# FP4 gated block of a two-layer decoder: three stages around it made into one

## Chip, cores and metric

One core of a Trainium2 chip. The metric is the device time of one execution in microseconds (us); lower is better. PE is TensorE, DVE is VectorE, ACT is ScalarE, POOL is GpSimd, SP is SyncE.

## What is computed

Two layers, each of cross attention and a feed forward, on x of 2 x 512 tokens by 256 and a context of 2 x 1024. The stages that the change touches, cut from the reference:

```python
# _L0_xattn_ref, its end: x is the norm after self attention (H = 16 heads, D = 256, F = 1024)
inter = jax.nn.gelu(x @ fi_w + fi_b, approximate=False)
x = _self_output(inter, x, fo_w, fo_b, fo_g, fo_be)    # norm(inter @ fo_w + fo_b + x) * fo_g + fo_be
# outside: x = x + tanh(g_xattn[0]) * that; then the FP4 feed forward (I = 704)
def fp4_linear(x, w):
    xq = fp4_quant_dequant(x)      # blocks of 16: scale = max|x| / 6, round to the FP4 grid, times scale
    wq = fp4_quant_dequant(w)
    return jnp.einsum('bsk,nk->bsn', xq, wq)
gate = fp4_linear(x, w_gate)
y = fp4_linear(x, w_up)
h = jax.nn.silu(gate) * y
return fp4_linear(h, w_down)
x = x + jnp.tanh(g_ffn[0]) * _L0_ffn_ref(_layernorm(x, axis=-1), ...)
# later, layer 1: attention with 8 heads of 64, then a mixture of 8 experts, top 4, and a shared one
```

## The kernel before

Tokens are eight tiles of 128 (TT = 8), 256 wide (D). Products run in f16 with each operand split into a high and a low half, three terms a product (`three_terms`). The program is a chain of blocks; in a block each engine runs a queue of its own, written out by hand, with waits on semaphores (`Signal`), and the next block starts when all engines are done.

Four blocks in a row matter here. `feed_forward_gelu` computes the GELU product in 16 groups on all eight PSUM banks; POOL adds the bias fo_b to z, the residual, beside it. `token_stage` with `down_weights` then does the fo product tile by tile, 24 matmuls each: DVE adds z to the product (`add_residual`), takes mean and variance, ACT the square root, DVE scales, adds the bias, and adds the gated result to `res`; PE turns the weights of the down product in between (`TurnedWeights`, 12 groups), ACT copies them.

`gate_up` normalises res (ACT, into z), quantises it in four items of two tiles (DVE `scale` and `round_up`, ACT `magnitude`, POOL `settle`, which ends in two instructions), splits it (ACT `high`, POOL `low`), turns it on PE and copies it back on ACT; then, tile by tile, gate and up products (`multiply`, 704 columns each in halves of 352), SiLU on ACT, the product with up on DVE, and the same quantisation, split and turn for h, eight items more. Item n of `turn` stands ahead of `multiply(n)` on PE, POOL runs `settle(n)` and then `low(n - 1)`, DVE `scale(n)` and then `round_up(n - 1)`. `norm_and_turn` is a `token_stage` for the down product: 18 matmuls a tile, DVE adds the gated product to res, takes the norm and splits the turned result for the next projection.

Far later `sparse_mixture` starts with routing: `rank_experts`, the first product of tile 0, and `place_tokens`, all on DVE and all ahead of the loop over tiles, whose first DVE step is `hidden_low(0)`; PE fills a table of slots in steps 2 to 4 (`table_step`), after POOL's `spread_tokens` and DVE's `hit_lanes`, and rows are gathered by it.

## Time and profile before

| | |
|---|---|
| median of 3 runs | 1246.93 us (1242.14 to 1249.97) |
| the profiled execution | 1241.83 us, its span 1240.1 us |
| PE busy | 1072.5 us (86% of the span) |
| DVE busy | 855.3 us (69%) |
| ACT busy | 619.7 us (50%) |
| POOL busy | 491.9 us (40%) |

Times inside the trace count from the start of the span. PEclk is the granted clock of PE as a share of full speed, 1.00 for 2.4 GHz and 0.50 for 1.2 GHz; in a stretch with both it is their mean. A releaser in brackets behind a row names what ended the idle time ahead of it.

### The profile page before, as it was taken

The numbers are of one execution on the slowest core, as the hardware profiler recorded it, in microseconds if no ns is written. First come the engines' busy times: TensorE is split into PE (matmuls) and PEld (weight loads), VectorE is DVE, ScalarE is ACT, GpSimd is POOL, SyncE is SP. The second block draws the span as 40 slices with busy tenths as digits, with TensorE's granted clock in tenths as the row PEclk, the third lists the DMA queues.
The fourth block names the chain that finished last, engine by engine and source line by source line (L and its number), as shares of the span: only waits on it lengthen the run. The fifth ranks groups of instructions, "written<-read, shape, count | busy, mean of one in ns | idle before, by whom it ended". The sixth has DMA issues, their size and how long they took to land. (4 is left out here: it accounts for less than half of the span.)

```text
span 1240.1 us, 24189 instructions
## 1 busy us (share of the span) xinstructions
PE 1072.5 (86%) x8434; PEld 612.0 (49%) x8434; DVE 855.3 (69%) x1604; ACT 619.7 (50%) x945; POOL 491.9 (40%) x434
## 2 busy tenths in 40 slices
PE   3889999987699996946658989999878999999995
PEld 1513333343223333534444457777645666666664
DVE  5799999826767737787645579999886456644442
ACT  4228888862155664425433478888631244433321
POOL 7179999000481000005540048885002134444432
PEclk9969999996689997977868999999988999999998
DMA  6541111001611100000002425554010244422223
GB/s 209 187 145 57 47 45 55 27 10 34 190 35 47 43 20 1 1 1 1 1 1 68 170 82 160 168 150 122 2 34 18 69 101 111 97 44 39 44 39 60
DMA packets 55871, 84.75 MB, mean 68 GB/s; under 512 B 10256, under 2 KB 37904, under 8 KB 55504
## 3 DMA queue, kind: packets, MB, share of 16 engines
q1 hardware_dynamic: 43280, 54.36, 14.2%
q0 software_dynamic: 12496, 29.10, 10.2%
q8 instruction: 63, 1.03, 0.3%
q14 instruction: 32, 0.26, 0.1%
HBM read 55.40 MB, written 22.71 MB: 63 GB/s over the span
## 5 line engine op out<-in xcount | busy, mean ns | idle before, releaser
L1564 DVE TENSOR_REDUCE part_max<-psum 128x1 f32<-128x512 f32 x256 | 160.8, 684 | 9.9 <-PE psum L1443 6.7
L1538 ACT ACTIVATE probs<-psum,mask_bias 128x1024 f32<-128x1024 f32 x128 | 141.6, 1113 | 38.8 <-PE psum L1452 38.2
L2653 POOL DMA_INDIRECT sums_dram<-weighted_rows,rows_of x39 | 61.8, 1586 | 151.9 <-DVE weighted_rows L2864 145.0
L1153 DVE TENSOR_REDUCE neg_max<-psum 128x1 f32<-128x512 f32 x128 | 84.3, 688 | 29.3 <-PE psum L1035 25.2
L1443 PE MATMUL psum<-k_stacks,q_stacks 49*128 49x512 f16 x256 | 90.5, 412 | 3.9 <-DVE part_max L1564 2.6
L1452 PE MATMUL psum<-q_stacks,k_stacks 50*128 50x512 f16 x256 | 92.1, 395 | 1.5 <-ACT probs L1538 1.2
L2789 ACT ACTIVATE hidden_hi<-psum 128x640 f16<-128x640 f32 x47 | 33.1, 704 | 120.4 <-PE psum L2707 120.4
L2851 DVE TENSOR_TENSOR prod<-psum,silu 128x682 f32<-128x682 f32 x47 | 40.8, 868 | 65.5 <-ACT silu L2807 65.5
L1804 ACT ACTIVATE xt_hi<-psum 128x512 f16<-128x512 f32 x128 | 70.3, 595 | 29.1 <-PE psum L1766 28.9
L190 PE MATMUL psum<-experts,slot_x_hi 128*128 x234 | 83.1, 355 | 2.0 <-issue 1.9
L1475 PE MATMUL psum<-probs,v_buf 128*32 128x256 f32 x1024 | 82.9, 396 | 1.1 <-ACT probs L1538 0.6
L191 PE MATMUL psum<-experts,slot_x_hi 128*128 x234 | 83.0, 355 | 0.0
L192 PE MATMUL psum<-experts,slot_x_lo 128*128 x234 | 82.9, 354 | 0.0
L1812 DVE SCALAR_TENSOR_TENSOR xt_lo<-psum,xt_hi 128x512 f16<-128x512 f32 x128 | 81.8, 680 | 1.1 <-ACT xt_hi L1804 1.1
L1819 DVE TENSOR_REDUCE neg_max<-psum 128x1 f32<-128x1024 f32 x64 | 78.1, 1222 | 4.6 <-PE psum L1754 2.6
L2807 ACT ACTIVATE silu<-psum 128x682 f32<-128x682 f32 x47 | 34.8, 740 | 83.5 <-PE psum L192 83.5
L1124 ACT ACTIVATE probs<-psum 128x1024 f32<-128x1024 f32 x64 | 61.9, 1015 | 24.8 <-PE psum L1052 24.8
L1794 ACT ACTIVATE ffn_weights<-psum,neg_max 128x1024 f32<-128x1024 f32 x64 | 71.5, 1116 | 1.1 <-DVE neg_max L1819 1.1
L2833 DVE TENSOR_TENSOR hidden_lo<-psum,hidden_hi 128x640 f16<-128x640 f32 x47 | 38.8, 825 | 47.4 <-ACT hidden_tails L2791 47.4
L190 PE MATMUL psum<-experts,hidden_hi 128*128 (+1 forms) x235 | 64.8, 276 | 6.9 <-DVE hidden_tails L2836 6.9
L1766 PE MATMUL psum<-ident,ffn_weights 128*128 128x128 f32 x512 | 68.5, 275 | 2.0 <-DVE xt_lo L1812 0.9
L1766 PEld LDWEIGHTS psum<-ident,ffn_weights 128*128 128x128 f32 x512 | 58.2, 140 | 20.2 <-issue 9.2
(457 smaller groups left out, 2941.7 us busy)
## 6 DMA issues: line engine op xcount, KB each, us to landing
z<-in_moe POOLq DMA_DIRECT2D x18, 512.0 KB, 4.1
z<-in_moe SPq DMA_DIRECT2D x9, 512.0 KB, 3.5
k_scr<-k_t_hi SPq DMA_DIRECT2D x16, 256.0 KB, 2.1
v_buf<-values SPq DMA_DIRECT2D x16, 256.0 KB, 2.4
k_buf<-k_scr SPq DMA_DIRECT2D x32, 128.0 KB, 3.1
k_scr<-k_t_lo SPq DMA_DIRECT2D x12, 256.0 KB, 2.4
k_stacks<-k_scr SPq DMA_DIRECT2D x32, 96.0 KB
z<-in_moe POOLq DMA_DIRECT2D x6, 468.0 KB, 3.8
```

Of the source, the lines that this page charges most:

```text
L190: pe.matmul(out, w_hi, x_hi, start=first, stop=False)
L191: pe.matmul(out, w_hi, x_lo, start=False, stop=False)
L192: return pe.matmul(out, w_lo, x_hi, start=False, stop=last)
L1153: dve.tensor_reduce(neg_max[:, r % 2, h, t:t + 1], candidate_bank(h), AX.X, ALU.max, negate=True).then_inc(m.maxed.sem, 1)
L1443: pe.matmul(candidate_bank(v, h), q_buf[rows, r % bufs, t * P:(t + 1) * P], k_buf[rows, r % bufs, c * BANK:(c + 1) * BANK], start=True, st ...
L1452: ins = pe.matmul(score_banks(u)[:, h, :], k_buf[rows, r % bufs, j * P:(j + 1) * P], q_buf[rows, r % bufs, :], start=True, stop=True)
L1475: ins = pe.matmul(m.psum[at:at + V_COLS, 6, cols], v_buf[:, r % 2, h, j - 1 + odd, :], probs[:, (k - 1 + odd) % 4, h, cols], start=j == 1 ...
L1538: act.activation(probs[:, u % 4, :, :], score_banks(u), ACT.Exp, bias=bias, scale=scale).then_inc(m.probs.sem, 1)
L1564: dve.tensor_reduce(part_max[:, r % 2, h, t, c:c + 1], candidate_bank(v, h), AX.X, ALU.max).then_inc(m.maxed.sem, 1)
L1766: ins = pe.transpose(turn_bank(u, h)[:, j * P:(j + 1) * P], probs[:, u % 2, h * BANK + j * P:h * BANK + (j + 1) * P], ident)
L1812: dve.scalar_tensor_tensor(pt_lo[:, u % 2, h * 4:(h + 1) * 4, :], turn_bank(u, h).rearrange("p (j q) -> p j q", q=P), PROBS_FACTOR, pt_hi[ ...
L1819: dve.tensor_reduce(neg_max[:, u % 4:u % 4 + 1], m.psum[:, (u % 2) * 2:(u % 2) * 2 + halves, :], AX.XY, ALU.max, negate=True).then_inc(m.m ...
```

## The change

The fo product with its norm, `gate_up` and the down product with its norm become one block, `feed_forward`, whose queues are written out by hand. The residual z of the fo norm is added on PE, by an f32 matmul of z with the identity ahead of the 24 product matmuls, into a ring of three PSUM slots (`fo_view`). Its statistics are taken from PSUM; ACT normalises (`fo_normalise`), POOL multiplies by the gain (`weigh`), DVE adds to res and takes the next statistics (`keep`). For that the gain and bias are multiplied by the gate beforehand and the bias is added to all of res on POOL, beside the GELU product (`prepare_residuals`). Gate and up share bank 1 and are computed in pieces of 512 and 192 columns; the down product of tile t - 4 follows `multiply(t)` on PE; turned halves go through a ring of three banks with a signal for each half; POOL lowers an item right after it settles it. h is kept in the buffer of the GELU result. In the mixture `place_tokens` is cut in three: `place_experts` in the old place, the rest behind the products of tiles 1 and 2, and the table is filled one step later.

```diff
-    def __init__(self, m, ident, groups, per_tile):
+    def __init__(self, m, ident, groups, per_tile, bank=6):
         self.m, self.ident, self.groups, self.per_tile = m, ident, groups, per_tile
+        self.bank = bank
     def view(self, i):
-        return self.m.psum[:, 6 + i % 2, 0:D].bitcast(F16)
+        return self.m.psum[:, self.bank + i % 2, 0:D].bitcast(F16)
...
-def gate_up(m, tmp, ident, res, z, x, wg, wu, h_t):
...
+def feed_forward(m, ident, ident16, res, z, x, fo, gain, wg, wu, wd, h_t, turned_weights, down_gain):
...
+    lag = 4
...
+        gate_out, up_out = flat[:, 0:FFN_H], flat[:, 3 * BANK - FFN_H:3 * BANK]
+        rest = FFN_H - BANK
+        def fo_view(t):
+            return m.psum[:, (2, 3, 7)[t % 3], 0:D]
+        def down_view(t):
+            return m.psum[:, (3, 7)[t % 2], 0:D]
+        def x_view(t):
+            return m.psum[:, t % 3, 0:D]
...
+            def first_product(t):
+                if t >= 3:
+                    pe.wait_ge(m.fo_normed.sem, m.fo_normed.at(t - 2))
+                pe.matmul(fo_view(t), ident, z[:, t, :], start=True, stop=False)
+                rows = slice(t * P, (t + 1) * P)
+                for k in range(len(fo.rows)):
+                    ins = three_terms(pe, fo_view(t), fo.x[0][:, k, rows], fo.x[1][:, k, rows],
+                                      fo.w[0][:, k, :], fo.w[1][:, k, :], False, k == len(fo.rows) - 1)
+                ins.then_inc(m.fo_made.sem, 1)
...
+                pe.wait_ge(m.copied.sem, m.copied.at(2 * (t // 2 + 1)))
+                if t >= 1:
+                    pe.wait_ge(m.silued.sem, m.silued.at(t))
+                columns(gate_out[:, 0:BANK], wg, t, 0, BANK)
+                if t >= 1:
+                    pe.wait_ge(m.evacuated.sem, m.evacuated.at(t))
+                else:
+                    pe.wait_ge(m.fo_normed.sem, m.fo_normed.at(TT - 1))
+                columns(gate_out[:, BANK:FFN_H], wg, t, BANK, FFN_H).then_inc(m.gate_made.sem, 1)
+                columns(up_out[:, rest:FFN_H], wu, t, rest, FFN_H)
+                pe.wait_ge(m.silued.sem, m.silued.at(t + 1))
+                columns(up_out[:, 0:rest], wu, t, 0, rest).then_inc(m.up_made.sem, 1)
...
+            for t in range(TT):
+                first_product(t)
+                turned_weights.turn(pe, t)
+            turn(0)
+            multiply(0)
+            turn(1)
+            multiply(1)
+            multiply(2)
+            turn(2)
+            multiply(3)
+            turn(3)
+            turn(pairs)
+            for t in range(lag, TT):
+                multiply(t)
+                turn(pairs + t - 3)
+                last_product(t - lag)
+            turn(pairs + 5)
+            last_product(4)
+            turn_normed(0)
+            turn_normed(1)
+            turn(pairs + 6)
+            last_product(5)
+            turn_normed(2)
+            turn_normed(3)
+            last_product(6)
+            turn(pairs + 7)
+            turn_normed(4)
+            last_product(7)
+            for t in range(5, TT):
+                turn_normed(t)
...
+            def fo_normalise(t):
+                act.wait_ge(m.fo_centred.sem, m.fo_centred.at(t // 2 + 1))
+                act.activation(z[:, t, :], fo_view(t), ACT.Identity, bias=fo_norm.shift[:, t:t + 1],
+                               scale=fo_norm.rstd[:, t:t + 1]).then_inc(m.fo_normed.sem, 1)
...
+            turned_weights.copy(act, 0)
+            turned_weights.copy(act, 1)
+            fo_deviation(0)
+            fo_normalise(0)
+            fo_normalise(1)
+            turned_weights.copy(act, 2)
+            in_deviation(0)
+            turned_weights.copy(act, 3)
             normalise(0)
+            fo_deviation(1)
+            fo_normalise(2)
+            fo_normalise(3)
+            magnitude(0)
+            turned_weights.copy(act, 4)
+            in_deviation(1)
+            fo_deviation(2)
+            turned_weights.copy(act, 5)
             normalise(1)
-            magnitude(0)
-            normalise(2)
+            fo_normalise(4)
+            fo_normalise(5)
             magnitude(1)
             high(0)
+            in_deviation(2)
+            copy(0)
+            fo_deviation(3)
+            normalise(2)
+            fo_normalise(6)
+            fo_normalise(7)
+            high(1)
+            magnitude(2)
+            in_deviation(3)
+            silu(0)
+            copy(1)
             normalise(3)
-            magnitude(2)
-            copy(0)
-            high(1)
-            silu(0)
+            silu(1)
+            high(2)
             magnitude(3)
-            copy(1)
-            high(2)
-            for t in range(TT):
+            magnitude(pairs)
+            for t in range(1, TT):
                 if t + 1 < TT:
                     silu(t + 1)
+                high(pairs + t - 2)
+                copy(t + 1 if t < 3 else pairs + t - 3)
                 magnitude(pairs + t)
-                high(pairs + t - 1)
-                copy(pairs + t - 2)
+            high(items - 2)
+            copy(items - 3)
+            out_deviation(1, (0, 1, 2, 3))
+            out_normalise(1, (0, 1))
             high(items - 1)
+            out_high(0)
+            out_high(1)
             copy(items - 2)
+            out_normalise(1, (2, 3))
+            out_high(2)
+            out_high(3)
+            out_deviation(2, (4, 5))
+            out_normalise(2, (4, 5))
             copy(items - 1)
+            out_high(4)
+            out_deviation(3, (6,))
+            out_normalise(3, (6,))
+            out_high(5)
+            out_high(6)
+            out_deviation(4, (7,))
+            out_normalise(4, (7,))
+            out_high(7)
...
+            def first_sum(t):
+                dve.wait_ge(m.fo_made.sem, m.fo_made.at(t + 1))
+                step(dve, measure(fo_norm, t, fo_view(t)))
+                if t % 2:
+                    steady(fo_norm, m.fo_variance, (t - 1, t))
...
+            def keep(t):
+                dve.wait_ge(m.fo_weighted.sem, m.fo_weighted.at(t + 1))
+                step(dve, dve.tensor_tensor(res[:, t, :], z[:, t, :], res[:, t, :], ALU.add))
+                step(dve, measure(in_norm, t, res[:, t, :]))
+                if t % 2:
+                    steady(in_norm, m.variance, (t - 1, t))
...
+            first_sum(0)
+            first_sum(1)
+            first_sum(2)
+            fo_centre(0)
+            first_sum(3)
+            keep(0)
+            keep(1)
+            in_centre(0)
+            fo_centre(1)
+            first_sum(4)
             scale(0)
-            centre(1)
-            for n in range(1, items):
-                scale(n)
-                round_up(n - 1)
+            keep(2)
+            keep(3)
+            first_sum(5)
+            in_centre(1)
+            round_up(0)
+            fo_centre(2)
+            scale(1)
+            first_sum(6)
+            keep(4)
+            keep(5)
+            first_sum(7)
+            in_centre(2)
+            round_up(1)
+            fo_centre(3)
+            scale(2)
+            keep(6)
+            keep(7)
+            round_up(2)
+            in_centre(3)
+            multiply_up(0)
+            scale(3)
+            scale(pairs)
+            round_up(3)
+            for t in range(1, TT):
+                multiply_up(t)
+                scale(pairs + t)
+                round_up(pairs + t - 1)
+                if lag <= t < TT - 1:
+                    last_sum(t - lag)
             round_up(items - 1)
+            last_sum(3)
+            out_steady((0, 1, 2, 3))
+            last_sum(4)
+            out_centre(1, (0, 1, 2, 3))
+            out_low(0)
+            out_low(1)
+            last_sum(5)
+            out_steady((4, 5))
+            out_low(2)
+            out_low(3)
+            out_centre(2, (4, 5))
+            last_sum(6)
+            out_steady((6,))
+            out_low(4)
+            out_centre(3, (6,))
+            last_sum(7)
+            out_steady((7,))
+            out_low(5)
+            out_centre(4, (7,))
+            out_low(6)
+            out_low(7)
...
+            def weigh(t):
+                pool.wait_ge(m.fo_normed.sem, m.fo_normed.at(t + 1))
+                pool.tensor_tensor(z[:, t, :], z[:, t, :], gain, ALU.mult).then_inc(m.fo_weighted.sem, 1)
...
+            for t in range(4):
+                weigh(t)
             settle(0)
+            weigh(4)
+            weigh(5)
             low(0)
             settle(1)
-            for n in range(2, items):
+            weigh(6)
+            weigh(7)
+            low(1)
+            settle(2)
+            low(2)
+            settle(3)
+            low(3)
+            for n in range(pairs, items):
                 settle(n)
-                low(n - 1)
-            low(items - 1)
-    m.products.close(2 * TT)
-    for signal in (m.variance, m.deviation, m.ready):
-        signal.close(2)
-    m.act_ready.close(pairs)
-    for signal in (m.silued, m.evacuated):
+                low(n)
...
-    table_step = {2: range(0, 3), 3: range(3, 6), 4: range(6, TT)}
+    table_step = {3: range(0, 3), 4: range(3, 6), 5: range(6, TT)}
...
+                    if s == 1:
+                        place_tokens(dve)
+                    if s == 2:
+                        describe_slots(dve)
...
+            def prepare_residuals(pool):
+                add_bias(m, pool, z[:, :, :], f["fo_b"][:, :], 0)
+                for name in ("fo_g", "fo_be"):
+                    m.pchain.step(pool, pool.tensor_tensor(f[name][:, :], f[name][:, :],
+                                                           tanh_g[:, 0:1].to_broadcast([P, D]), ALU.mult))
+                add_bias(m, pool, res[:, :, :], f["fo_be"][:, :], 0)
+            feed_forward_gelu(m, fi, x_views, hid, f["fi_b"], 8, prepare_residuals)
             down_weights = TurnedWeights(m, ident16[:, :],
-                                         list(turn_groups(wd, [P] * KC, FFN_ROWS, wd_t)), 2)
-            token_stage(m, tmp, z, z, Product(fo, hid, [P] * 8, D, add_residual),
-                        f["fo_g"][:, :], f["fo_be"][:, :], lambda dve, t: gated(0)(dve, t, z[:, t, :]),
-                        weights=down_weights)
-            down_weights.close()
+                                         list(turn_groups(wd, [P] * KC, FFN_ROWS, wd_t)), 2, 0)
+            feed_forward(m, ident[:, :], ident16[:, :], res, z, x_views, Product(fo, hid, [P] * 8, D, None),
+                         f["fo_g"][:, :], wg_t, wu_t, wd_t, tuple(v[:, 0:6, :] for v in hid), down_weights,
+                         tanh_g[:, 2:3])
         s_l0.close()
         s_heads = ExitStack()
         result = sb("heads_out2", [P, QT, B * 8, 64], F32, s_wide, "right")
         values = sb("values2", [P, B, 8, NCTX // P, 129], F16, s_heads, "right")
         operands = WideOperands(m, lambda name, shape, dt: sb(name + "2", shape, dt, s_heads, "right"),
                                 q2_scr, k2_scr, NCTX, 64)
-        with ExitStack() as scope:
-            h_t = pair_of("hid_t", [P, 6, T], scope)
-            gate_up(m, tmp, ident16[:, :], res, z, x_views, wg_t, wu_t, h_t)
-            norm_and_turn(product=Product(wd_t, h_t, FFN_ROWS, D, gated(2)))
```

## Rows read from the trace of the kernel before

**Rows 1.** Busy by stage: us, PE, PEld, DVE, ACT, POOL, PEclk, DMA, GB/s.

```profile
493.00:517.50 24.50, 22.47 (x96) 9.69 (x96) 18.60 (x32) 12.28 (x17) 4.50 (x1) 0.93 0.00 1
517.50:545.50 28.00, 22.68 (x216) 20.00 (x216) 21.30 (x64) 6.18 (x21) 0.00 (x0) 0.97 0.00 1
545.50:640.00 94.50, 47.84 (x321) 30.82 (x322) 62.85 (x114) 44.62 (x68) 48.90 (x37) 0.73 0.00 1
640.00:664.40 24.40, 21.46 (x160) 15.16 (x160) 16.68 (x56) 5.89 (x17) 0.00 (x0) 0.92 0.00 1
916.50:952.50 36.00, 29.96 (x224) 19.20 (x225) 25.99 (x70) 8.33 (x13) 8.83 (x8) 0.82 0.03 8
```

**Rows 2.** Waits, 545 to 642: us in total, times, longest us.

```profile
PEld psum L2152 <- POOL ffn_split L2336: 26.4, 8, 5.5
```

**Rows 3.** Timeline, GELU stage, POOL and DVE: start us, us, instruction [idle before].

```profile
493.02 4.50 POOL L215 TENSOR_TENSOR z<-z,L_xattn_fo_b 128x2048 f32<-128x2048 f32 x1 [116.01 <-POOLq L250]
496.51 1.30 DVE L1984 CAST gelu_hi<-gelu_out 128x512 f16<-128x512 f32 x1 [3.87 <-ACT gelu_out L1976]
...
514.97 0.43 DVE L1984 CAST gelu_hi<-gelu_out 128x512 f16<-128x512 f32 x1
...
516.27 0.43 DVE L1984 CAST gelu_hi<-gelu_out 128x512 f16<-128x512 f32 x1
516.73 0.69 DVE L1985 TENSOR_TENSOR gelu_lo<-gelu_out,gelu_hi 128x512 f16<-128x512 f32 x1
```

**Rows 4.** Timeline of the FP4 part, DVE and POOL.

```profile
583.29 0.89 DVE L2287 TENSOR_TENSOR ffn_hid<-psum,ffn_hid 128x704 f32<-128x704 f32 x1 [4.02 <-PE psum L192]
...
587.90 0.88 DVE L2287 TENSOR_TENSOR ffn_hid<-psum,ffn_hid 128x704 f32<-128x704 f32 x1
588.06 1.52 POOL L2327 TENSOR_TENSOR ffn_hid<-ffn_hid,ffn_grid 128x704 f32<-128x704 f32 x1 [4.61 <-DVE ffn_hid L2309]
...
589.65 1.39 POOL L2328 TENSOR_TENSOR ffn_hid<-ffn_hid,ffn_amax 128x704 f32<-128x704 f32 x1
589.73 1.34 DVE L2297 TENSOR_SCALAR ffn_inv<-ffn_amax 128x44 f32<-128x44 f32 x1
...
628.16 1.62 POOL L2336 TENSOR_TENSOR ffn_split<-ffn_hid,ffn_split 128x704 f16<-128x704 f32 x1
628.44 2.09 DVE L2309 TENSOR_TENSOR ffn_hid<-ffn_hid,ffn_grid 128x704 f32<-128x704 f32 x1
```

**Rows 5.** Timeline of DVE, landmarks.

```profile
520.63 0.42 DVE L2945 TENSOR_TENSOR z<-psum,z 128x256 f32<-128x256 f32 x1 [3.21 <-PE psum L192]
...
526.31 0.42 DVE L2945 TENSOR_TENSOR z<-psum,z 128x256 f32<-128x256 f32 x1
...
573.68 0.88 DVE L2287 TENSOR_TENSOR ffn_hid<-psum,ffn_hid 128x704 f32<-128x704 f32 x1
...
663.92 0.42 DVE L322 TENSOR_TENSOR xt_lo<-psum,xt_hi 128x256 f16<-128x256 f32 x1 [0.42 <-ACT xt_hi L296]
```

**Rows 6.** Busy time of two neighbouring stretches of the FP4 part, columns as above.

```profile
587.70:592.50 4.80, 0.00 (x0) 0.00 (x0) 4.66 (x7) 0.79 (x1) 4.37 (x3) 0.93 0.01 2
592.50:595.30 2.80, 2.73 (x18) 2.03 (x19) 1.99 (x4) 1.24 (x2) 0.70 (x2) 0.50 0.02 6
```

**Rows 7.** Timeline of ACT, the load of the SiLU table and its first use.

```profile
564.40 1.28 ACT L2225 ACT_TABLE_LOAD   x1
...
566.81 0.76 ACT L2225 ACTIVATE ffn_hid<-psum 128x704 f32<-128x704 f32 x1 [1.12 <-PE psum L192]
```

**Rows 8.** Timeline of the start of the mixture, DVE, POOL and PE.

```profile
927.91 0.41 DVE L2545 TENSOR_TENSOR is_order<-rank,orders 128x256 f32<-128x256 f32 x1
...
930.83 1.46 DVE L2556 TENSOR_TENSOR tile_hit<-tiles,slot_tile 128x1248 f16<-128x1248 f16 x1
...
933.53 8.83 POOL L2579 TENSOR_TENSOR spread_kinds<-tile_hit,slot_kinds 128x468 f16<-128x468 f16 x8 [75.78 <-DVE slot_kinds L2565]
...
934.52 0.40 PE L190 MATMUL psum<-experts,hidden_hi 128*128 128x256 f16 x1 [4.72 <-DVE hidden_tails L2836]
```

211 lines of the change are left out of this document (133 added, 78 removed).

## Prediction

> **What bounds the kernel now.** I read the table by stage first [rows 1]. The four stages that the change touches last 24.5 (GELU product), 28.0 (fo product and its norm), 94.5 (FP4 part) and 24.4 us (down product and norm), from 493.0 to 664.4. No engine fills the third: in 94.5 us PE is busy 47.84, DVE 62.85, ACT 44.62 and POOL 48.90, and PE's granted clock is 0.73. In the second and fourth PE is nearly full (22.68 of 28.0, 21.46 of 24.4) and POOL does nothing. So the third is bound by a ring of waits, the other two by PE, and a block that lets them overlap has room: PE needs 92.0 us of 146.9 at clocks between 0.73 and 0.97.
>
> Next the waits of the FP4 part [rows 2]: in this stage PE's weight loads wait 26.4 us for POOL's low halves. The timeline shows why POOL is late. DVE steps from one tile's product to the next in 4.61 us where POOL leaves it alone (583.29 to 587.90), with 4.02 us of idle before it, every second tile [rows 4]. And where POOL works, DVE instructions that read SBUF twice or as a plain scalar operation wait for POOL's running instruction to end: the 589.73 one takes 1.34 us and ends at 591.07, as POOL's does (589.65 + 1.39); the 628.44 one takes 2.09 us behind POOL's 628.16 + 1.62 [rows 4]. I call this the lock. It decides much here, because the merged block puts POOL beside DVE far more.
>
> Last the landmarks that I carry to the other side [rows 4, 5]: first fo product taken at 520.63, DVE's product of tile 1 at 573.68, last rounding ended at 630.53 (628.44 + 2.09), last split ended at 664.34.
>
> **The change part by part.** *GELU stage.* POOL had one instruction there, z plus bias, 4.50 us; DVE's first cast waits for it, 1.30 us long, ending 0.3 us after POOL's end [rows 3]. Now two 128x256 products (estimate 0.65 us each, 4.50 x 256/2048 being 0.56, and a start) and a second 4.50 us addition, on res, follow. By the lock POOL and DVE then alternate: DVE loses about 0.65 + 0.65 + 4.5 = 5.8 us by 505.4. It wins back what its pace leaves: a group each 1.30 us (514.97 to 516.27), of which cast and subtraction need 0.43 + 0.69 less an overlap of 0.05 [rows 3], 14 groups, 2.5 to 3.2 us. The stage ends 2.7 us later (bounds 0 and 3.8). PE is done at its old time, since eight banks stand between, and so idles about 5 us instead of 2.3.
>
> *Its clock.* After 4.8 us of idle PE ran at clock 0.50 for 2.8 us [rows 6]; here it enters fo at 520.5 behind such a gap. A fo product costs 2.84 us at full clock (520.63 to 526.31 is two) [rows 5]. Half of the first at half clock, with the identity matmul ahead of it, adds 2.5 us (bounds 0 and 3.3). First product: 520.6 + 2.7 + 2.5 = 525.8, **+5.2**.
>
> *The identity matmul.* Eight f32 matmuls of 256 columns. No row has one; the f16 ones of a product are 24 in 2.6 us, 0.11 each, so at least 0.11 and, at four times that, 0.43 us. I take 0.35. PE waits on its ring in this part, so only the first tiles feel it (below 1 us in all). What it replaces, DVE's addition of 0.42 us a tile [rows 5], was on a DVE as full as PE.
>
> *Head, first product to DVE's product of tile 1.* Before: 53.05 us (520.63 to 573.68). After, DVE has for four pairs two sums, centre, two residual additions with their statistics, centre (4.8 us, by the 0.42 of an addition and its like), and scale and rounding (3.0, an estimate: the 4.61 of a tile less its product's 0.9, by 512 of 704 columns): 31 us, plus about 5.5 us for product, scale and rounding of the next tile. The rest is order. PE has three slots for fo products and a slot is freed only by ACT's normalisation: product 3 waits until 533.9 (third product 532.2, sums, centre, 0.55 on ACT) and DVE idles 3.7 us; product 5 waits for normalisation 2, which stands on ACT behind the first pair's second norm: 543.0, made 546.0; product 7 likewise starts 551.1, made 554.2. Scales 1 and 2 share their time with POOL's settle (2.2 us a pair) and lose 0.9 to 1.2 us each; residual additions 4 to 7 wait for POOL's weighing behind it. Tile 7's addition ends at 565.7. Then all is serial: square root 0.35, the load of the SiLU table 1.28 (before it lay in a wait: loaded at 564.40, used at 566.81 [rows 7]), SiLU 0.76, the last up columns at half clock 1.0: product of tile 0 at 569.1. Turn, copies and normalisation of pair 3 (0.8 + 1.1 + 1.1) hold scale 3 until 571.9; scales 3 and 4 and a rounding (2.2 + 2.7 + 1.0 + 0.7 for the lock) give tile 1 at 578.5. That is 52.7 us, **-0.3** (bounds -7, if PE's ring stalls half as much, and +5, a lock wait more in each pair).
>
> The Trainium skill, page "ScalarE: Activation LUTs", section "What ACT_TABLE_LOAD costs", counts a further 1.38 us of drain with each switch of table, 2.66 us in all. The row shows the load alone, 1.28 us [rows 7]. By the page the head would be 1.4 us longer and the forecast 1234 instead of 1233.
>
> *Steady slots, tile 1 to the last rounding.* Before: 56.85 us for seven tiles. A slot now holds product, scale, rounding (4.61) and, for three of them, a down sum (1.15). POOL settles and lowers a tile in 1.52 + 1.39 + about 1.5 us [rows 4] plus 1 us for ACT's high half between, and it starts when DVE's rounding ends: 1.0 to 1.4 us of the next scale fall under settle, 1.2 to 1.5 us of the rounding under low. ACT's high also stands behind SiLU of the next tile, which can wait for PE. Slots come out as 6.4, 7.6, 7.5, 7.1, 6.8, 8.1 us, and the last with two roundings 11: 54.5, **-2.4**. Bounds: 4.61 x 7 + 3 x 1.15 + 1.3 = 37 if the lock cost nothing, 72 if it were strict (below). I take the middle since PE's clock stays up: its work per tile is (47.84 + 21.46)/8 = 8.7 us at about 0.78 [rows 1], 6.8 at full clock, inside 7.3, and its gaps fall under 3 us. Seven down products' worth of PE time, 18 matmuls each, move under these slots.
>
> *Tail.* Before: 33.8 us (630.53 to 664.34): POOL's last settle and low, turns and copies, a block change, then the stage of eight down products, 24.4 us [rows 1]. After, tiles 5 to 7 are left: POOL is two items behind (low 7 ends 9.5 us after the last rounding), then PE's and ACT's fixed orders: turns of normed tiles 0 and 1, turn 6, down 5, turns 2 and 3, down 6, turn 7, its copies (17 us after), down 7, sum, square root, centre, normalise, turn, two splits (5.5): 22.7 us, **-11.1** (bounds -17, the bare chain of tile 7, and -6, PE at half clock throughout). A third table load lies here under POOL's settle.
>
> *Removed blocks.* Two block changes go; they lie between the landmarks and are counted. TurnedWeights moves from banks 6 and 7 to 0 and 1, at nothing: the same instructions under the same products; uncovered it would be 0.3 us a tile.
>
> *Mixture.* DVE's placing of the tokens stands before hidden_lo of tile 0, and PE idles 4.72 us [rows 8] and then runs at half clock. It is cut in three: the second part (2.92 us, 927.91 to 930.83) goes behind the product of tile 1, the third (2.5, to just ahead of POOL's start at 933.53) behind that of tile 2. PE then loses nothing at tile 0. But POOL's spreading (8 in 8.83 us) starts 6 us later and PE's table steps, moved back one step, wait for it about 1.2 us; DVE's lane comparisons, alternating with POOL, delay hidden_lo of tile 2. Third down product ends 6.2 us earlier; part is lost at the next table step: **-5.5** (bounds -3 and -7.5). Gathers are issued one step later, at about the old time, and still land before PE needs them; if not, 1 to 2 us. Nothing else is queued behind on POOL or SP: SP's eight stores still wait for the scaled rows.
>
> **Sum.** +5.2 - 0.3 - 2.4 - 11.1 - 5.5 = -14.1. The profiled execution is 1241.83 (span 1240.1 and 1.7 around it): 1227.7. It lies 5.1 below the median of the three runs, 1246.93, from which the forecast is 1232.8, say 1233.
>
> **Rivals.** (a) *The lock is cheap*: POOL's and DVE's phases slide past each other, slots fall to 5.7 (-11) and the GELU end keeps its time (-3): 1219. For it: every second tile shows 4.61 us now. Against: POOL starts settle by DVE's own rounding, so the phase is fixed. (b) *Slower*: the lock becomes strict. If all five sharing instructions of a slot wait for POOL, DVE's and POOL's work add up, 4.61 + 4.4 + 1 = 10 us a slot, 7 x 2.7 = +19, and PE's gaps of 5 us bring half clock into the down products (+8): 1260. It decides from 9.7 us a slot, where the gain of 14 is gone. For it: the 589.73 and 628.44 rows each lose the whole rest of POOL's instruction. Against: two of the five come when POOL waits for ACT. (c) *The block does not do what it says*: head, slots and tail give back as much as they overlap, POOL's lag eats the tail (-3 in place of -11), and only the mixture gains: 1241.
>
> **How the numbers follow.** Forecast 0.55 (1225 to 1241), (a) 0.17, (b) 0.10, (c) 0.18. A change of this kernel shows from about 1%, 12.5 us: faster below 1234.5, slower above 1259.4. Faster: 0.17 of (a), 0.36 of the forecast's, some of (c), 0.55. Slower: half of (b) and a little for a lower clock, 0.07. Same: 0.38. The range holds the forecast, (c) and (a)'s end: 1218 to 1248.
>
> **What would show it.** GELU's last subtraction near 520 and a DVE instruction of some 4.5 us in it; first fo sum near 526; table load of SiLU on the chain ahead of DVE's product of tile 0; slots of 6.5 to 8 us with DVE instructions ending with POOL's; last split near 656; PE without the 4.72 us gap at tile 0 of the mixture. It is wrong if DVE's work beside POOL costs no more than alone, if PE's three fo slots stall it more than 8 us, or if the mixture's table step waits longer than the gap it replaces.

## The result, and the profile after

The changed kernel took 1226.43 us in the median of four runs (1225.10 to 1234.61), the kernel before 1246.52 in four runs beside it; the ratio is 0.9867, with a 95% interval of 0.9828 to 0.9907. The forecast was 1233, so the kernel gained 20 us (11.6 to 21.4 by the interval) where 14 were expected, inside the range. The profiled execution took 1225.1, its span 1223.4.

The table by stage answers to [rows 1]: start and end, length, then busy time of PE, PEld, DVE, ACT and POOL, granted clock, DMA. The stretches are the GELU product, the head (first product to DVE's product of tile 1), the slots and the tail.

```profile
493.00:519.50 26.50, 22.55 (x96) 9.68 (x96) 22.32 (x32) 12.28 (x17) 10.69 (x4) 0.93 0.00 1
519.50:577.40 57.90, 42.89 (x302) 30.88 (x302) 36.57 (x99) 23.89 (x52) 17.28 (x18) 0.88 0.00 1
577.40:629.40 52.00, 39.02 (x307) 25.99 (x308) 49.69 (x69) 23.28 (x34) 33.60 (x23) 0.94 0.00 1
629.40:652.80 23.40, 13.31 (x105) 9.70 (x103) 11.15 (x35) 14.63 (x29) 7.10 (x5) 0.85 0.00 0
```

In the slots DVE is now busy 49.69 of 52.00 us and PE's clock is 0.94 (0.73 before): the ring of waits has become a bound by DVE, whose busy time includes waits for POOL inside its instructions, as the slot below shows. In the tail no engine is filled, so there it is still a ring. Next the landmarks, from the timeline of DVE and POOL; they answer to [rows 3, 5].

```profile
499.49 4.57 POOL L230 TENSOR_TENSOR res<-res,L_xattn_fo_be 128x2048 f32<-128x2048 f32 x1
499.73 4.88 DVE L2000 TENSOR_TENSOR gelu_lo<-gelu_out,gelu_hi 128x512 f16<-128x512 f32 x1
...
518.80 0.69 DVE L2000 TENSOR_TENSOR gelu_lo<-gelu_out,gelu_hi 128x512 f16<-128x512 f32 x1
524.88 0.43 DVE L2422 BATCH_NORM_STATS2 fo_norm_stats<-psum 128x6 f32<-128x256 f32 x1 [5.38 <-PE psum L207]
...
528.29 0.43 DVE L2422 BATCH_NORM_STATS2 fo_norm_stats<-psum 128x6 f32<-128x256 f32 x1 [2.76 <-PE psum L207]
...
531.54 0.43 DVE L2422 BATCH_NORM_STATS2 fo_norm_stats<-psum 128x6 f32<-128x256 f32 x1 [2.40 <-PE psum L207]
...
568.68 0.89 DVE L2462 TENSOR_TENSOR ffn_hid<-psum,ffn_hid 128x704 f32<-128x704 f32 x1 [1.43 <-PE psum L207]
...
577.37 0.88 DVE L2462 TENSOR_TENSOR ffn_hid<-psum,ffn_hid 128x704 f32<-128x704 f32 x1
...
627.27 2.09 DVE L2489 TENSOR_TENSOR ffn_hid<-ffn_hid,ffn_grid 128x704 f32<-128x704 f32 x1
...
652.41 0.42 DVE L2502 TENSOR_TENSOR xt_lo<-psum,xt_hi 128x256 f16<-128x256 f32 x1 [1.24 <-ACT xt_hi L2347]
```

These give each term of the sum its measured size. The last three lines of the table have landmarks behind the block: DVE's product of tile 0 of the mixture and its addition of tile 6.

| stretch | before | after | difference | predicted |
|---|---|---|---|---|
| first product taken by DVE | 520.63 | 524.88 | +4.25 | +5.2 |
| head | 53.05 | 52.49 | -0.56 | -0.3 |
| slots, tile 1 to last rounding | 56.85 | 51.99 | -4.86 | -2.4 |
| tail | 33.81 | 23.47 | -10.34 | -11.1 |
| last split to the mixture's tile 0 | 260.20 | 258.79 | -1.41 | 0 |
| mixture, tile 0 to tile 6 | 52.48 | 46.76 | -5.72 | -5.5 |
| tile 6 to the end of the span | 263.08 | 265.02 | +1.94 | 0 |
| sum | | | -16.70 | -14.1 |

In the mixture TensorE's gap of 4.72 us [rows 8] is gone; what is left is 1.00 us of waiting for POOL in the table step, where 1.2 was expected. Timeline of DVE and PE:

```profile
911.62 0.87 DVE L3128 TENSOR_TENSOR prod<-psum,silu 128x682 f32<-128x682 f32 x1 [0.79 <-ACT silu L3084]
...
930.63 0.38 PE L2958 MATMUL psum<-spread_kinds,z 128*128 128x117 f16 x4 [1.00 <-POOL spread_kinds L2856]
...
958.38 0.48 DVE L3134 SCALAR_TENSOR_TENSOR res<-psum,tanh_g,res 128x256 f32<-128x256 f32 x1 [0.93 <-PE psum L3037]
```

PE's timeline shows its waits in the block: the block change after the GELU product, three waits for a slot of the first products, and the one long gap of the tail.

```profile
519.88 0.67 PE L2172 MATMUL psum<-z,ident 128*128 128x256 f32 x2 [4.18 <-PEq L1968]
...
533.24 0.70 PE L2172 MATMUL psum<-z,ident 128*128 128x256 f32 x2 [1.51 <-ACT z L2291]
...
542.69 0.70 PE L2172 MATMUL psum<-z,ident 128*128 128x256 f32 x2 [1.77 <-ACT z L2291]
...
550.97 0.70 PE L2172 MATMUL psum<-z,ident 128*128 128x256 f32 x2 [1.36 <-ACT z L2291]
...
636.73 0.69 PE L2245 MATMUL psum<-ident,z 128*128 128x128 f32 x2 [5.89 <-ACT z L2342]
```

One slot of the steady part, DVE and POOL; it answers to [rows 4]:

```profile
583.56 1.52 POOL L2585 TENSOR_TENSOR ffn_hid<-ffn_hid,ffn_grid 128x704 f32<-128x704 f32 x1 [1.21 <-DVE ffn_hid L2489]
584.32 0.89 DVE L2476 TENSOR_REDUCE ffn_amax<-ffn_hid 128x44 f32<-128x704 f32 x1
585.16 1.39 POOL L2586 TENSOR_TENSOR ffn_hid<-ffn_hid,ffn_amax 128x704 f32<-128x704 f32 x1
585.24 1.35 DVE L2477 TENSOR_SCALAR ffn_inv<-ffn_amax 128x44 f32<-128x44 f32 x1
...
587.19 0.89 DVE L2480 TENSOR_TENSOR ffn_hid<-ffn_hid,ffn_inv 128x704 f32<-128x704 f32 x1
587.52 1.93 POOL L2594 TENSOR_TENSOR ffn_split<-ffn_hid,ffn_split 128x704 f16<-128x704 f32 x1 [0.97 <-ACT ffn_split L2316]
587.99 1.66 DVE L2488 TENSOR_SCALAR ffn_grid<-ffn_grid 128x704 bf16<-128x704 bf16 x1
...
616.53 0.33 DVE L2488 TENSOR_SCALAR ffn_grid<-ffn_grid 128x704 bf16<-128x704 bf16 x1
```

The same operation on the maxima while POOL stood still, DVE's timeline of the kernel before:

```profile
571.17 0.18 DVE L2297 TENSOR_SCALAR ffn_inv<-ffn_amax 128x44 f32<-128x44 f32 x1
```

The scalar operation of 585.24, 0.18 us in the clear, ends at 586.59 with POOL's settling (586.55); the one of 587.99, 0.33 in the clear, ends at 589.65, 0.2 behind POOL's low half. The reduction at 584.32 runs beside POOL at its usual 0.89. So two instructions of this slot pay, 2.5 us together, and DVE waits for PE nowhere in it, so nothing hides them. In the later slots, where down products run, POOL's low half waits for ACT's high half (2.3 and twice 3.5 us) and the operation on the grid is in the clear. Row by row, DVE's instructions in the seven slots take 14.2 us more than in the clear.

### The profile page after: what moved, and what is told of

Same layout as the page of the kernel before. It is cut to its first block and busy times, and to the rows that moved or that the text cites. A ratio compares the mean times of both kernels' runs of the same rounds, so it can differ in the third digit from the quotient of the medians.

```text
span 1223.4 us, 24202 instructions
## 1 busy us (share of the span) xinstructions
PE 1071.6 (88%) x8450; PEld 610.8 (50%) x8450; DVE 857.1 (70%) x1570; ACT 625.0 (51%) x955; POOL 508.1 (42%) x445
## 3 DMA queue, kind: packets, MB, share of 16 engines
q1 hardware_dynamic: 43280, 54.36, 14.1%
```

## The experiments

All are edits of the changed kernel unless said otherwise. Medians, each with the ratio to the kernel before on the same chip:

| kernel | median us | ratio, 95% interval | block from GELU's end |
|---|---|---|---|
| changed kernel | 1226.43 | 0.9867 (0.9828 to 0.9907) | 133.34 |
| mixture alone, on before | 1241.22 | 0.9975 (0.9953 to 0.9997) | |
| block alone | 1233.15 | 0.9897 (0.9875 to 0.9918) | 134.98 |
| residual on DVE | 1226.66 | 0.9842 (0.9819 to 0.9865) | 131.80 |
| no added POOL work | 1223.07 | 0.9819 (0.9790 to 0.9848) | 131.34 |
| six slots | 1225.66 | 0.9852 (0.9827 to 0.9877) | 132.55 |
| tail order | 1222.91 | 0.9834 (0.9808 to 0.9859) | 130.54 |
| short low halves | 1220.85 | 0.9799 (0.9770 to 0.9829) | 125.80 |
| TensorE kept busy | 1222.28 | 0.9815 (0.9790 to 0.9840) | 132.45 |
| inverses in PSUM | 1223.11 | 0.9813 (0.9775 to 0.9852) | 129.66 |
| high half first | 1225.91 | 0.9850 (0.9810 to 0.9891) | 132.26 |
| four edits together | 1217.87 | 0.9787 (0.9750 to 0.9824) | 127.99 |
| all | 1211.01 | 0.9741 (0.9710 to 0.9773) | 120.92 |

The last column is read from each profile: end of the last GELU subtraction to end of the last split. It is there because the last GELU subtraction, behind identical code, ended anywhere from 517.0 to 524.4 in the eight kernels that leave the GELU stage alone; medians a few us apart can't be told apart by one span, stretches inside the block can.

**Mixture alone and block alone.** The first is the kernel before with the mixture's hunks of the diff, the second the changed kernel without them (as in the diff: `table_step`, `place_tokens` cut in three).

> The kernel before with the mixture's part of the change alone: placing of the tokens cut in three, table steps one step later. Theory A (the edit pays by itself): TensorE's gap of 4.72 us at tile 0 is gone, and DVE's addition of tile 6 comes about 46.8 us after the product of tile 0 instead of 52.5 as in the kernel before, so 5.7 us less: about 1241. Rival B (later work takes it back): the loop over the gathered tiles waits now and then for its rows (steps of 7 us and more among steps of 6.19), and a head that ends earlier only waits longer there; then 2 to 4 us are left: 1243 to 1245, with more long steps than in the kernel before.

> The changed kernel with the mixture's part undone, so the merged block alone. Theory A (the block gains, mostly at its tail): the last split ends 11.5 us earlier than in the kernel before, and the projection behind it starts with less of its time at half clock, 1.3 us more: 1233 to 1235. Rival B (the block gives back what it overlaps, and the mixture carries the result): 1240 or more.

The mixture alone gained 4.4 us against its runs of before (1245.59; 0.4 to 5.9 by its interval), the block alone 12.4; together 16.8, where the changed kernel shows 16.7 between the two profiles and 20 between medians. In the block alone the last split came 10.0 us earlier (654.32), not 11.5, since its first sum was late (the last section has this). From tile 0 to tile 6 the mixture alone took 46.78 us (922.22 to 969.00), as expected. With that part undone, timeline of DVE:

```profile
913.13 0.87 DVE L3123 TENSOR_TENSOR prod<-psum,silu 128x682 f32<-128x682 f32 x1 [0.79 <-ACT silu L3079]
...
965.61 0.48 DVE L3129 SCALAR_TENSOR_TENSOR res<-psum,tanh_g,res 128x256 f32<-128x256 f32 x1 [0.93 <-PE psum L3032]
```

That is 52.48, the figure of before. From tile 6 to the end the four profiles have 263.1 (before), 265.0 (changed), 266.7 (mixture alone) and 266.0 (block alone). Over all profiles it is 262.7 to 266.7 in the twelve kernels with the mixture's edit and 263.1 and 266.0 in the two without, so the rival (the loop takes the gain back) isn't borne out; what makes this scatter of 4 us wasn't looked for.

**Residual on DVE**, its move to TensorE undone:

```diff
-                pe.matmul(fo_view(t), ident, z[:, t, :], start=True, stop=False)
...
+                dve.tensor_tensor(z[:, t, :], fo_view(t), z[:, t, :], ALU.add).then_inc(m.fo_kept.sem, 1)
...
-                    pe.wait_ge(m.fo_normed.sem, m.fo_normed.at(t - 2))
+                    pe.wait_ge(m.fo_kept.sem, m.fo_kept.at(t - 2))
```

> The changed kernel with the residual of the first norm added by DVE out of PSUM into z (one 128x256 addition a tile) instead of by TensorE through the identity; the PSUM slot of a product is then free after that addition and no longer after ACT's normalisation. Theory A (TensorE's three slots stall the head): the three waits of 1.5, 1.8 and 1.4 us and eight identity products of about 0.5 us go, the eighth product is made near 545 us instead of 554, and DVE's product of tile 1 comes 2 to 5 us earlier: 1221 to 1225. Theory B (DVE is the fuller engine of the head): eight additions of 0.42 us and the steps between them lie on DVE's path, tile 1 comes 3.4 to 4 us later: 1229 to 1231. Theory C (the head is bound by the chain of norms, weighing, scales and the load of the table, which neither touches): within 1 us of the changed kernel.

Timeline of DVE:

```profile
525.24 0.42 DVE L2438 TENSOR_TENSOR z<-psum,z 128x256 f32<-128x256 f32 x1 [4.64 <-PE psum L207]
...
528.16 0.42 DVE L2438 TENSOR_TENSOR z<-psum,z 128x256 f32<-128x256 f32 x1 [1.82 <-PE psum L207]
...
530.93 0.42 DVE L2438 TENSOR_TENSOR z<-psum,z 128x256 f32<-128x256 f32 x1 [1.46 <-PE psum L207]
...
533.77 0.42 DVE L2438 TENSOR_TENSOR z<-psum,z 128x256 f32<-128x256 f32 x1 [1.34 <-PE psum L207]
...
576.31 0.88 DVE L2463 TENSOR_TENSOR ffn_hid<-psum,ffn_hid 128x704 f32<-128x704 f32 x1
```

The fourth product came 8.5 us after the first (11.7 with the identity), and still tile 1 came only 51.07 after it, 1.4 earlier than with the identity. Counted from GELU's end, 520.59 here, tile 1 is 2.2 us earlier (55.72 against 57.88) and the block 1.5 us shorter; the medians can't tell the two kernels apart (ratios of 0.9842 and 0.9867 with intervals that overlap). From 539.3 on DVE worked almost without a gap to 566. So the outcome lies between theories A and C. The products give the price of the identity at full clock: second to third 3.25 us with it, 2.77 without, 0.48 each.

**Six slots**, to part the slots' stall from the residual's engine:

```diff
-            return m.psum[:, (2, 3, 7)[t % 3], 0:D]
+            return m.psum[:, (2, 3, 7, 4, 5, 6)[t % 6], 0:D]
```

> The changed kernel with six PSUM slots for the first products instead of three (the banks that the turned halves use later), the identity kept. With the residual on DVE the fourth product came 8.5 us after the first instead of 11.7, yet DVE's product of tile 1 moved only from 52.5 to 51.1 us after the first product, because DVE was without a gap from 14 to 40 us after it. Theory A (both the slots and DVE's additions cost, and hid each other): here the slots are free and DVE has no additions, so tile 1 comes 48 to 50 us after the first sum: 1222 to 1224. Theory B (the order written out for ACT and DVE sets the head, whatever the slots): 51.5 to 52.5 us, within 1 us of the changed kernel.

```profile
534.16 0.43 DVE L2422 BATCH_NORM_STATS2 fo_norm_stats<-psum 128x6 f32<-128x256 f32 x1 [2.29 <-PE psum L207]
...
574.80 0.88 DVE L2462 TENSOR_TENSOR ffn_hid<-psum,ffn_hid 128x704 f32<-128x704 f32 x1
```

By DVE's timeline the fourth sum comes 10.0 us after the first (524.16), tile 1 comes 50.64 after the first: 1.85 of the 4.6 us of slot waits are worth something. That lies between A and B. The rest of the head is put down to the order written out for ACT and DVE, which no run changed. From GELU's end (518.78) tile 1 comes after 56.02 us, within 0.3 of the 55.72 with the residual on DVE. So what that kernel gained is the stall of the slots, and the engine that adds the residual hardly matters. The tail was 24.50 us here (23.47), so the block kept 0.8.

**No added POOL work** in the GELU product (the three instructions left out, and with them that part of the result):

```diff
-                for name in ("fo_g", "fo_be"):
-                    m.pchain.step(pool, pool.tensor_tensor(f[name] ..., tanh_g ..., ALU.mult))
-                add_bias(m, pool, res[:, :, :], f["fo_be"][:, :], 0)
```

> The changed kernel without POOL's three added instructions in the GELU product: gain and shift of the first norm are not multiplied by their tanh and the shift is not added to res, so this part of the result is left out. Theory A (the lock and then the clock delay the first product, as in the prediction): DVE's subtraction of 4.9 us falls to 0.7, the last subtraction ends near 517.4 instead of 519.5, TensorE's gap ahead of the first product shrinks from 4.2 to about 2.1 us, and the first sum comes at 521 to 522.5 instead of 524.9; DVE's product of tile 1 follows by as much: 1222 to 1224. Rival B (the delay is taken up further on, in the waits for PSUM slots and for the weighing): the first sum comes earlier, tile 1 does not: within 1 us of the changed kernel.

**TensorE kept busy** over the same gap, and behind the last turns:

```diff
+            pe.wait_ge(m.act_ready.sem, m.act_ready.at(10))
+            for _ in range(16):
+                pe.matmul(m.psum[:, 0, :], w[0][:, 0, 0:P], x[0][:, 0, 0:BANK], start=True, stop=True)
...
+            turn_normed(6)
+            idle(8)
+            turn_normed(7)
+            idle(4)
```

`idle(n)` issues n such matmuls into a bank that is no longer read.

> The changed kernel with matmuls into PSUM banks that nobody reads any more, where TensorE idles: 16 of 128x512 behind the last GELU product, and 8 and 4 behind the last turns of the block. Theory A (the idle TensorE costs the clock of the work that follows: the first product ran mostly at 0.50, and the projection behind the block for about 3 us): granted clock near 1.0 in the 4 us behind 520 and behind 653, the first sum 2 to 2.5 us earlier, the projection 1.3 earlier: 1222 to 1224. Rival B (the first product's delay is taken up by the waits for slots and weighing behind it): only the projection gains, 1225. Rival C (the clock falls all the same, or the added products delay the block's end): 1226 or more.

Without POOL's work the stage takes 24.09 us from the start of POOL's first addition (494.64) to the last subtraction's end (518.73), in the changed kernel 26.35 (493.14 to 519.49): 2.26 less. PE then waits 2.30 us, and DVE's first sum is 3.72 behind GELU's end (5.39 in the changed kernel). Timelines of PE and DVE:

```profile
519.12 0.67 PE L2172 MATMUL psum<-z,ident 128*128 128x256 f32 x2 [2.30 <-PEq L1968]
...
522.45 0.43 DVE L2422 BATCH_NORM_STATS2 fo_norm_stats<-psum 128x6 f32<-128x256 f32 x1 [3.72 <-PE psum L207]
```

With TensorE kept busy it is 3.73. Windows of the changed kernel (start and end, length, then the columns of the table by stage), ahead of the first sum and at the start of the projection behind the block:

```profile
519.88:524.88 5.00, 5.00 (x30) 3.77 (x31) 0.00 (x1) 0.00 (x0) 0.39 (x1) 0.66 0.00 0
653.22:657.83 4.61, 4.61 (x14) 1.80 (x15) 0.69 (x1) 0.73 (x2) 2.44 (x2) 0.63 0.02 4
```

The same with TensorE kept busy:

```profile
518.24:521.57 3.33, 3.33 (x30) 2.92 (x31) 0.01 (x1) 0.00 (x0) 0.38 (x1) 1.00 0.00 0
650.69:655.29 4.60, 4.59 (x22) 2.12 (x23) 1.38 (x2) 1.70 (x3) 2.44 (x2) 1.00 0.17 55
```

Thirty matmuls in 3.33 us instead of 5.00: the clock's price is 1.67 us, and the first sum of the kernel without POOL's work is earlier by as much (3.72 instead of 5.39). In both, tile 1 keeps its distance to the first sum (52.10 and 52.66), so the delay was on the path, as theory A of the two has it. For the projection theory A holds and yet nothing is left: eight more matmuls fit into the same 4.6 us, but from the last split to the mixture's tile 0 it is 258.76 against 258.79. The traces show where the gain went. For 230 us the kernel kept busy stays 1.67 us ahead; then comes the output product of the next attention, whose first matmul follows an idle of 2.87 us in both kernels. Windows of its first 5 us, the changed kernel and the one kept busy:

```profile
883.95:888.95 5.00, 4.34 (x38) 3.67 (x39) 3.24 (x11) 1.65 (x3) 0.00 (x0) 1.00 0.01 2
879.75:884.75 5.00, 5.00 (x31) 3.84 (x32) 1.73 (x5) 1.44 (x2) 0.00 (x0) 0.66 0.01 2
```

Behind the same idle the clock stayed at 1.00 in the one and fell in the other, which costs the 1.7 us again. Of the fourteen profiles ten have 1.00 there and four 0.66 (this kernel, tail order, four edits, all). Whether that goes with the kernel or with the execution isn't shown, as each kernel has one profile. The kernel before, at 0.50 over the start of the projection, has 260.20 in all; 1.1 of its 1.4 us more arise in the first 7 us, and it keeps them, as its clock is 1.00 in the later product.

**Tail order.** TensorE turns item 6 and makes down product 5 ahead of the turns of normed tiles 0 and 1, and down products 6 and 7 move ahead in the same way; ACT's copies of items 6 and 7 follow. The lines below show the first of these moves.

```diff
             last_product(4)
-            turn_normed(0)
-            turn_normed(1)
             turn(pairs + 6)
             last_product(5)
+            turn_normed(0)
+            turn_normed(1)
...
             out_deviation(1, (0, 1, 2, 3))
+            copy(items - 2)
             out_normalise(1, (0, 1))
```

> The changed kernel with another order in the tail: TensorE turns item 6 and makes down product 5 ahead of the turns of normed tiles 0 and 1, and ACT's copies of items 6 and 7 stand ahead of the normalisations and high halves that held them. Theory A (the tail is bound by the orders of TensorE and ACT, as in the prediction; TensorE's idle 5.89 us at 630.8 to 636.7 holds back work that was ready): down product 7 starts at 643 to 644 instead of 646.6, the tail falls from 23.5 to 20 or 21 us: about 1223. Rival B (the tail is bound by POOL's lag of two items, the last low half at 639.5, and the chain behind it): the last product still waits for that chain, tail 22.5 to 23.5 us, within 1 us.

PE and DVE:

```profile
630.56 1.46 PE L2195 MATMUL psum<-ident,ffn_split 128*128 128x128 f16 x12 [2.34 <-POOL ffn_split L2594]
...
639.76 0.28 PE L205 MATMUL psum<-ffn_weights,gelu_hi 128*128 128x256 f16 x1 [0.83 <-ACT gelu_lo L2326]
...
647.12 0.42 DVE L2502 TENSOR_TENSOR xt_lo<-psum,xt_hi 128x256 f16<-128x256 f32 x1 [1.24 <-ACT xt_hi L2347]
```

The gap of 5.89 is gone, and down product 7 starts 13.0 us behind the last rounding instead of 17.2. Last rounding to last split is 20.76 us (626.78 to 647.54) instead of 23.47: theory A. Behind the block 1.4 us of it are missing again (260.19 from the last split to the mixture's tile 0); they are lost in the output product of the next attention, at a clock of 0.66, as above, and not at the block.

**Short low halves** (POOL makes the low halves of tiles from 64 of 704 columns; the other columns' low halves are left out, and a memset at the block's start is longer):

```diff
-                pool.tensor_tensor(split[:, n % split_slots, 1, 0:width(n)], values(n), ...
+                wide = width(n) if n < pairs else 64
+                pool.tensor_tensor(split[:, n % split_slots, 1, 0:wide], values(n)[:, 0:wide], ...
```

> The changed kernel with POOL's low halves of tiles made of the first 64 of 704 columns alone, so the other columns' low halves are left out. A low half falls from 1.5 to about 0.2 us; DVE has the same instructions. Theory A (the lock: DVE's rounding addition waits for POOL's low half, 1.66 us instead of 0.96, and the last ones 2.1): the addition falls to about 1.0, slots from 7.06 to 6.2 to 6.5 us, six of them and the last stretch give 4 to 6, and the shorter last low half gives 1.3 in the tail: 1219 to 1222. Rival B (the slot is set by TensorE's work or by the ring of turn, copy and SiLU): DVE's addition gets shorter and its wait for TensorE longer, slots stay at 6.9 to 7.1: 1224 to 1226.

DVE and POOL:

```profile
588.53 1.35 DVE L2477 TENSOR_SCALAR ffn_inv<-ffn_amax 128x44 f32<-128x44 f32 x1
590.80 0.72 POOL L2595 TENSOR_TENSOR ffn_split<-ffn_hid,ffn_split 128x64 f16<-128x64 f32 x1 [0.96 <-ACT ffn_split L2316]
591.28 0.45 DVE L2488 TENSOR_SCALAR ffn_grid<-ffn_grid 128x704 bf16<-128x704 bf16 x1
```

The expectation named the wrong instruction: the 1.66 us belong to the scalar operation on the grid, not to the addition behind it. It fell to 0.45, slots from 7.1 to 5.87 where no down product runs, seven slots from 51.99 to 47.22. Theory A, by 4.8 us and more than its 6.2 to 6.5 a slot, with 2.9 more in the tail where 1.3 were expected. DVE's bare slot is 4.61 [rows 4]; with the 1.17 that the untouched 1.35 row still loses it is 5.78, and 5.87 was measured.

**Inverses in PSUM**, the other locked instruction (down products 0 to 3 then share one bank, and their waits follow):

```diff
-            return m.psum[:, (3, 7)[t % 2], 0:D]
+            return m.psum[:, 7 if t in (4, 6) else 3, 0:D]
...
-                a, i = amax[:, n % slots, 0:count], inv[:, 0:count]
+                a = amax[:, n % slots, 0:count]
+                i = inv[:, 0:count] if n < pairs else m.psum[:, 7, 0:count]
```

> The changed kernel with the 44 inverses of a tile's scales in PSUM (bank 7, the down products 0 to 3 then take turns in one bank alone) instead of SBUF. In a slot of the changed kernel the plain scalar operation that makes the inverses from the maxima (128x44) takes 1.35 us beside POOL's settling and 0.18 in the clear, and the one on the 128x704 grid 1.66 beside POOL's low half and 0.33 in the clear. Theory A (the wait is for DVE's and POOL's common way into SBUF, and an operation with one end in PSUM needs no such wait): the first falls to about 0.2, the second then comes ahead of POOL's low half and falls too, slots from 7.1 to 5.9 to 6.2 us, 5 to 8 us in all: 1219 to 1222. Theory B (reading SBUF is enough to wait): 1.35 stays, slots 7.0 to 7.2, within 1 us of the changed kernel, or 1 us more for the down products that share a bank. Theory C (the stall only moves: POOL's low half then meets the next instruction): the first falls, another one grows, slots 6.6 to 7.0: 1223 to 1226.

```profile
589.49 0.21 DVE L2481 TENSOR_SCALAR psum<-ffn_amax 128x44 f32<-128x44 f32 x1
...
591.92 2.11 DVE L2493 TENSOR_TENSOR ffn_hid<-ffn_hid,ffn_grid 128x704 f32<-128x704 f32 x1
```

In DVE's timeline the operation falls from 1.35 to 0.21, and the rounding addition rises from 0.89 to 2.11 behind a low half that POOL began at 591.77: theory C in its mechanism, though slots of 6.3 us where no down product runs lie between A and C. The last three are 7.85, 8.00 and 10.35 (7.06, 8.00 and 9.75 in the changed kernel), the first two of these with 1.65 us of waiting for PE. So the seven slots give only 1.5 us; the tail, 21.32, gives 2.2, and the block gained 3.7. Whether the shared bank causes the waits for PE wasn't tried. The Trainium skill, page "SBUF — State Buffer", section "Who interferes with whom", lets DVE and GpSimd share one pair of ports that goes to the first for its whole instruction, and keeps out of this a DVE instruction that reads SBUF once outside the modes that take both ports. The reduction of 0.89 beside POOL agrees. The 0.21 with one end in PSUM agrees too if that end takes the operation out of such a mode; the trace names no mode, so no run shows this.

**High half first** on ACT, ahead of SiLU of the next tile:

```diff
+                high(pairs + t - 2)
                 if t + 1 < TT:
                     silu(t + 1)
-                high(pairs + t - 2)
```

> The changed kernel with ACT's high half of item t+2 ahead of SiLU of tile t+1 in its order, not behind it. Theory A (POOL's lag is made by ACT's order: its low halves wait 22.3 us for high halves, up to 5.5 in one): the waits of 3.5 us at 611 and 619 go, slots of 8.0 become 7.1, the last low half comes earlier: 1224 to 1225. Rival B (in most slots high starts within 1 us of the settling anyway, and where it doesn't DVE is not waiting for it): within 1 us. Rival C (SiLU comes later and with it TensorE's last up columns, for which DVE's product waits): slots 7.3 to 8, 2 to 5 us more: 1228 to 1231.

The two slots of 8.00 and 9.75 us became 7.13 and 8.39, and another of 6.96 became 8.28; the seven together fell by 0.84. So the gain of A and the loss of C both appear and nearly cancel; the median can't tell, and the size is that of B.

**Four edits together, then all.** The first moves POOL's three instructions to the start of the block and takes the six slots, the tail's order and filled gaps behind the last turns; the second adds inverses in PSUM, high half first, and `idle(12, 0)` ahead of `turn(pairs + 6)`.

> The changed kernel with four edits: POOL's three instructions on gain, shift and res moved from the GELU product to the start of the block, where POOL waits 13 us for its first weighing; six slots for the first products; the tail's order of the earlier run; and 6, 6 and 4 matmuls into a bank that nobody reads behind the last turns. Theory A (they lie one after another on the path and add up): first sum 3.4 us earlier as without POOL's work, head 50.6 instead of 52.5, tail 20.8 instead of 23.5, the projection behind the block at full clock: 8 us in all, 1217 to 1219. Rival B (POOL's 6 us at the block's start stretch DVE's sums or delay the weighing): the head gives 2 to 4 us back, 1220 to 1223.

> The last kernel (POOL's work later, six slots, tail order, filled end) with the inverses in PSUM, ACT's high half ahead of SiLU, and 12 more matmuls that nobody reads ahead of the turn of item 6, where TensorE idled 3.9 us and then made down product 5 at half clock (4.2 us instead of 2.2). Theory A (they add up once more): slots of 6.3 instead of 7.0 where no down product runs and about 7.1 instead of 8.0 at the end, 4 us; down product 5 at full clock, 1.5 us: 5 us less than the last kernel, 1212 to 1214. Rival B (POOL's and ACT's ring of settling, high and low half, 6.3 us a slot, is now the bound and ACT's order changes nothing): 3 us less, 1214 to 1216. Rival C (the edits disturb each other, down products that share a bank stall TensorE): no gain over the last kernel, 1217 or more.

The first gave 1217.87: first sum 3.72 behind GELU's end, head 50.63, tail 21.68, which is 0.9 more than with the tail's order alone; theory A. The projection ran at a clock of 1.00, but from the last split to the mixture it is 258.76, as the clock fell in the output product of the next attention. The second gave 1211.01, just under the 1212 to 1214 of theory A, and a ratio of 0.9741 to the kernel before: slots 46.85, tail 19.73, no part of the gains inside the block lost. Its interval (0.9710 to 0.9773) lies below that of the changed kernel.

## Why the prediction came out as it did

The direction, the two largest terms and what binds each stretch were right; the gain was larger than forecast, by 2.6 us between the profiles (16.7 against 14.1) and 3.4 more between the medians, since the profile of before lay 4.7 below the median of these runs and that of after 1.3 below its own. That scaling is a guess any forecast from one execution makes. That the sum came within 2.6 us is in part luck: the two stretches that it left out, -1.41 and +1.94, nearly cancel, and the second is inside the scatter from tile 6 to the end.

**GELU stage and clock.** DVE's subtraction stood 4.88 us behind POOL's 4.57, as argued from the lock, and GELU ended 2.1 later (519.49) against 2.7. From there to the first product it is 5.39 us, 3.21 before: 2.2 more against 2.5, of which the clock is 1.67 and the identity 0.48. In all +4.25 instead of +5.2. Lock and clock were each shown by taking the cause away.

**Identity.** 0.48 us, outside the bounds of 0.11 to 0.43, which had been put together from f16 rows. It matters little: with the stall of the slots gone, tile 1 comes 56.02 us behind GELU's end with the identity and 55.72 with the residual on DVE. Adding the residual on PE, the step that removes DVE's additions, shows no gain in any run.

**Head.** -0.56 against -0.3. The milestones held: the third wait for a slot ended at 550.97 (551.1 forecast), tile 0 at 568.68 (569.1), tile 1 at 577.37 (578.5). The bound of -7 for half the stall of PE's ring was too wide: without any stall six slots gave 1.85. The load of the table stood on the path as foreseen; timeline of ACT, which answers to [rows 7]:

```profile
565.11 0.20 ACT L2283 ACTIVATE ffn_norm_rstd<-ffn_norm_rstd 128x2 f32<-128x2 f32 x1 [2.41 <-DVE ffn_norm_rstd L2426]
565.33 1.28 ACT L2334 ACT_TABLE_LOAD   x1
566.62 0.76 ACT L2334 ACTIVATE ffn_hid<-psum 128x704 f32<-128x704 f32 x1
```

The load follows the square root at once and SiLU follows the load at once: 1.28 us, and no further 1.38 as the Trainium skill's page "ScalarE: Activation LUTs", section "What ACT_TABLE_LOAD costs", has it. The forecast with the row's price was the better one.

**Slots.** This is the term that was mis-sized: -2.4 forecast, -4.86 measured. The slots came out as 6.03, 7.09, 7.10, 6.96, 7.06, 8.00 and 9.75 instead of 6.4, 7.6, 7.5, 7.1, 6.8, 8.1 and 11. The step behind it, that part of the scale and of the rounding falls under POOL, was right in kind, and its two waits in a plain slot, 1.17 and 1.33 us, lie inside the 1.0 to 1.4 and 1.2 to 1.5 of the forecast. With 4.61 they make the 7.1 that was measured; the 7.5 and 7.6 written down lie at the upper end of the forecast's own parts (6.8 to 7.5) or above it, and the last stretch with two roundings took 9.75, where 11 was. Above the 37 us of a free lock the forecast had 17.5 us of waits; 15.0 were measured, 14.2 of them beside POOL and 0.75 for PE. The short low halves showed that the lock, not TensorE, sets the plain slot. Rival (a), the lock is cheap, would have needed slots of 5.7; rival (b), strict, about 10, from 9.7 on.

**Tail.** -10.34 against -11.1, bound by TensorE's and ACT's orders as said; another order took 2.7 more out of the tail.

**Behind the block.** Not in the sum: -1.41, of which 1.1 arise as the projection no longer starts wholly at half clock (0.63 over its first 4.61 us; 0.50 from 664.73 to 669.34 in the kernel before). **Mixture.** -5.72 against -5.5, the table step's wait 1.00 against 1.2. Rival (c), that only the mixture gains, is excluded by the block alone (0.9897).

## What to carry to other kernels

When a merge lets DVE and POOL run side by side, list each DVE instruction with two SBUF inputs, or of the plain scalar kind between SBUF and SBUF, that starts while POOL runs: the waits of these, not busy time, are the price of the overlap (14.2 us in the slots here), and taking away one such wait can move the next instruction into POOL's way, as the inverses in PSUM showed. A step moved to another engine pays only if the old or the new engine ends last there; try the move alone before giving it credit. After a merge, look for the one gap on TensorE where its fixed order waits for late work while ready work stands behind it; here reordering it took 2.7 us out of the tail, where moving the residual shows no gain. Follow a gain to the end of the program: 1.7 us won at the projection were lost 230 us later to another fall of the clock.
